# Transposing x1 by VectorE blocks and DRAM, and taking the incidence product in one pass

**Trace summary.** One profiled execution on the slowest core, in us unless ns is written; L12 is line 12 of the kernel. 1 busy time (PEld: TensorE's weight loads), 2 busy tenths in 40 slices (PEclk: granted clock), 3 DMA queues, 4 the chain that ended last, 5 costly groups with the idle time before them and its releaser, 6 DMA issues.

```text
span 462.9 us, 11865 instructions
## 1 busy us (share of the span) xinstructions
PE 453.1 (98%) x3378; PEld 428.8 (93%) x3378; DVE 368.5 (80%) x1237; ACT 282.6 (61%) x587; POOL 304.6 (66%) x523
## 2 busy tenths in 40 slices
PE   7999999999999999999999999999999999999994
PEld 7889999999999999999999999999999999999993
DVE  3897888777897877788877788877788887787965
ACT  3645655657655666755566755565765565764664
POOL 2475666776766776766686766676766677667654
PEclk9999999999999999999999999999999999999997
DMA  8430012221122221021221012211012211101012
GB/s 251 137 91 3 2 69 68 70 68 32 41 69 71 68 68 49 19 68 68 68 68 57 22 57 68 68 68 68 24 44 68 68 69 58 38 23 35 1 36 91
DMA packets 20191, 27.91 MB, mean 60 GB/s; under 512 B 2496, under 2 KB 11200, under 8 KB 20160
## 3 DMA queue, kind: packets, MB, share of 16 engines
q1 hardware_dynamic: 19872, 27.54, 18.3%
q10 hardware_dynamic: 288, 0.00, 0.0%
HBM read 19.14 MB, written 8.39 MB: 59 GB/s over the span
## 4 chain that ended last, share of the span: by engine, by line
PE 94%; DVE 2%; DMA 2%; SPq 1%; issue 1%; POOL 0%; ACT 0%; POOLq 0%; DVEq 0%; ACTq 0%
PE bank L330 19%; PE bank L331 19%; PE bank L332 19%; PE bank L406 12%; PE bank L466 6%; PE bank L477 6%; PE bank L382 6%; PE bank L430 3%; PE bank L373 3%; DMA b_half<-in_L_gnn_b_dram 2%; DVE ln_stats L907 0%; SPq L276 0%; DVE y_pre L1021 0%; DVE last_stats L1026 0%; SPq L287 0%
## 5 line engine op out<-in xcount | busy, mean ns | idle before, releaser
L654 ACT ACTIVATE h_relu<-h_pre 128x512 f32<-128x512 f32 x64 | 40.4, 632 | 98.2 <-DVE h_pre L938 97.7
L330 PE MATMUL bank<-w2g_hi,sh_hi 128*128 128x256 f32 x256 | 77.1, 301 | 0.5 <-issue 0.5
L1238 POOL TENSOR_TENSOR ln_rstd<-ln_ve,neg_half 128x2 f32<-128x2 f32 x95 | 67.6, 712 | 7.4
L331 PE MATMUL bank<-w2g_lo,sh_hi 128*128 128x256 f32 x256 | 71.7, 280 | 0.0
L332 PE MATMUL bank<-w2g_hi,sh_lo 128*128 128x256 f32 x256 | 71.5, 279 | 0.0
L953 DVE TENSOR_TENSOR sh_lo<-bank,sh_hi 128x512 fp32r<-128x512 f32 x64 | 44.1, 689 | 28.6 <-ACT sh_hi L668 28.6
L406 PE MATMUL bank<-s_mat,h_norm 128*128 128x128 f32 x512 | 63.0, 275 | 0.2 <-ACT h_norm L661 0.2
L1236 POOL TENSOR_TENSOR ln_ve<-ln_mv,eps_row 128x2 f32<-128x2 f32 x63 | 12.9, 206 | 73.5 <-DVE ln_mv L922 73.3
L406 PEld LDWEIGHTS bank<-s_mat,h_norm 128*128 128x128 f32 x512 | 60.0, 192 | 0.9 <-ACT h_norm L661 0.7
L661 ACT ACTIVATE h_norm<-h_relu,ln_shift,ln_rstd 128x512 f32<-128x512 f32 x64 | 48.9, 809 | 9.4 <-DVE ln_shift L946 9.4
L330 PE MATMUL bank<-w1T_hi,sx_hi 128*128 128x512 f32 x128 | 51.4, 401 | 0.0
(11 more groups left out here) (114 smaller groups left out, 1293.4 us busy)
## 6 DMA issues: line engine op xcount, KB each, us to landing
x_in<-in_x_dram SPq DMA_DIRECT2D x32, 256.0 KB, 2.7
out_dram<-y SPq DMA_DIRECT2D x31, 256.0 KB, 2.1
adj_in<-in_adj_dram SPq DMA_DIRECT2D x32, 128.0 KB, 2.7
adjT<-in_adj_dram SPq DMA_DIRECT2D x32, 128.0 KB, 2.5
w1T<-in_L_gnn_W_dram SPq DMA_DIRECT2D x2, 256.0 KB, 3.8
w2T<-in_L_gnn_W_dram SPq DMA_DIRECT2D x1, 512.0 KB, 6.9
wq<-in_L_gnn_Wq_dram SPq DMA_DIRECT2D x1, 258.0 KB, 4.0
wk<-in_L_gnn_Wk_dram SPq DMA_DIRECT2D x1, 258.0 KB, 5.4
```

The source lines that it names most:

```text
L330: pe.matmul(psum, hi, r_hi, start=start, stop=False)
L331: pe.matmul(psum, hi, r_lo, start=False, stop=False)
L1238: pool.tensor_tensor(rstd[:, :], ve[:, :], neg_half[:, :], ALU.pow).then_inc(rstd_done, 1)
```

**Starting point.**

| what | value |
|---|---|
| median of 3 | 464.95 us (464.87 to 465.19) |
| profiled execution, its own time | 464.74 us |
| its span | 462.9 us |
| TensorE matmul busy | 453.1 us (98%) |
| VectorE busy | 368.5 us (80%) |
| ScalarE busy | 282.6 us (61%) |
| GpSimd busy | 304.6 us (66%) |
| mean granted TensorE clock | 0.995 |
| DMA | 27.91 MB, mean 60 GB/s |

**Reference program.**

```python
# block 1: two convolutions that share H and w
H  = (adj != 0);  w = adj[0, :]
Dn = 1 / (H @ w);  Be = 1 / H.sum(axis=0)
conv(x, W, b) = Dn[:, None] * (H @ (Be[:, None] * (H.T @ (x @ W.T)))) + b
h  = layer_norm(relu(conv(x, W1, b1)), gamma, beta)     # 128 x 512
x1 = layernorm(x + conv(h, W2, b2) + x)                 # 128 x 256
# block 2: attention
q, k, v = x1 @ Wq.T + bq, x1 @ Wk.T + bk, x1 @ Wv.T + bv
p  = adj * exp(q @ k.T)
y  = layernorm(x1 + (p / p.sum(axis=1, keepdims=True)) @ v)
```

**Change tried.**

- x1 is no longer transposed by TensorE, except for the last two pairs. VectorE transposes it in blocks of 32x32 (`transpose_blocks`); one DMA stores the blocks to a DRAM buffer and four DMAs load them back, each partition group of 32 taking the blocks of its features. ScalarE and VectorE split the landed tile; the copy of x1T out of PSUM goes away for these pairs.
- x1 is normalised by ScalarE with a scale and a shift, where VectorE did it with a mean and a scale. GpSimd forms the shift.
- The incidence product takes H as fp32r and the weighted incidence as two fp32r halves (rounded part and rest) side by side, 260 columns in one product for each graph. ScalarE copies the second half out of PSUM and VectorE adds the two into `s_mat`. ScalarE rounds the first row and the edge degrees, GpSimd forms their rests.
- z of a pair comes one iteration later, values, scores and attention too, and the order within an iteration is another on every engine. The result is stored one iteration later (LAG 5 to 6).

```diff
-    LAG = 5
-
-    FIRST_AHEAD = 2
-    ATT_BEHIND = 3
+    LAG = 6
+
+    FIRST_AHEAD = 4
+    ATT_BEHIND = 5
+    BLOCKS, Q = P // 32, 32
...
-        hT = sb("hT", [P, G, C])
+        hT = sb("hT", [P, G, C], F32R)
...
-        hb = sb("hb", [P, G, C + 2])
+        be_parts = sb("be_parts", [P, G, 2], F32R)
+        hb = sb("hb", [P, G, 2, C + 2], F32R)
+        s_rest = sb("s_rest", [P, G, C + 2])
...
+        x1_blocks = sb("x1_blocks", [P, BLOCKS, DC, G, Q])
+        x1_dram = nc.dram_tensor("x1_dram", [RING, BLOCKS, Q, BLOCKS, G * DC * Q], F32, kind="Internal").ap()
+        x1T = sb("x1T", [P, RING, BLOCKS, DC, G, Q])
...
+        def by_pe(p):
+            return isinstance(p.lap, int) and p.number >= PAIRS - 2
...
+        def by_feature(t):
+            return t.rearrange("p a d g c -> p a (d g) c").rearrange("p a q c -> p q a c")
...
+            def store_x1(p):
+                s = p.slot
+                wait(sp, x1_blocked, p.number + 1)
+                sp.dma_start(x1_dram[s].rearrange("a r b e -> (a r) (b e)"),
+                             x1_blocks[:, :, :, :, :].rearrange("p b d g c -> p (b d g c)")).then_inc(x1_stored[s], 16)
+
+            def load_x1T(p):
+                s = p.slot
+                wait(sp, x1_stored[s], p.lap * 16 + 16)
+                for b in range(BLOCKS):
+                    sp.dma_start(x1T[b * Q:(b + 1) * Q, s].rearrange("p a d g c -> p a (d g c)"),
+                                 x1_dram[s].rearrange("a r b e -> r a b e")[:, :, b, :]).then_inc(x1T_landed[s], 16)
...
             def node_matrix(p):
...
+                    wait(pe, s_ready[1], p.back(1).number + 1)
                     for g in range(G):
                         wait(pe, hT_ready[g], p.number + 1)
-                        last = pe.matmul(b_first[:, g * (C + 2):(g + 1) * (C + 2)], hT[:, g, :], hb[:, g, :],
-                                         start=True, stop=True)
-                    last.then_inc(s_done, 1)
+                        if s_bank(p, g) is b_conv2[g]:
+                            wait(pe, u_ready[g], p.back(2).number + 1)
+                        pe.matmul(s_bank(p, g)[:, 0:2 * (C + 2)], hT[:, g, :], hb[:, g].rearrange("p s c -> p (s c)"),
...
             def iteration(p):
+                values(p.back(5))
+                scores(p.back(5))
                 sh(p.back(2), 1)
                 sh(p.back(2), 0)
-                x1_transposed(p.back(3))
-                attention(p.back(4))
-                out2(p.back(2), 1)
                 out1(p.back(1), 1)
                 out1(p.back(1), 0)
+                out2(p.back(2), 1)
                 out2(p.back(2), 0)
                 node_matrix(p)
-                z_transposed(p.back(3))
+                z_transposed(p.back(4))
+                attention(p.back(5))
                 sx(p, 0)
                 sx(p, 1)
-                values(p.back(3))
-                scores(p.back(3))
...
+            def first_row_rounded(p):
+                if p.exists():
+                    for g in range(G):
+                        wait(act, s_done[g], p.back(1).number + 1)
+                    wait(act, adj_landed[p.slot], p.lap * 16 + 16)
+                    act.activation(hb[:, :, 0, C:C + 1], adj_in[:, p.slot, :, 0:1], ACT.Copy).then_inc(w_hi_ready, 1)
+
+            def edge_degree_rounded(p):
+                if p.exists():
+                    wait(act, hb_ready, p.back(1).number + 1)
+                    wait(act, be_ready, p.number + 1)
+                    act.activation(be_parts[:, :, 0:1], be[:, :].unsqueeze(2), ACT.Copy).then_inc(be_hi_ready, 1)
+
+            def copy_s_rest(p):
+                if p.exists():
+                    for g in range(G):
+                        wait(act, s_ready[g], p.back(1).number + 1)
+                        wait(act, s_done[g], p.number + 1)
+                        act.activation(s_rest[:, g, :], s_bank(p, g)[:, C + 2:2 * (C + 2)], ACT.Copy).then_inc(s_rest_copied[g], 1)
...
+            def normalise_x1(p):
+                if p.exists():
+                    if by_pe(p.back(1)):
+                        wait(act, x1T_done, nth_by_pe(p.back(1)))
+                    else:
+                        wait(act, x1_blocked, p.back(1).number + 1)
+                    wait(act, x1_bv_ready, p.back(1).number + 1)
+                    wait(act, shift2, p.number + 1)
+                    for g in range(G):
+                        last = act.activation(x1[:, g, :], u[:, g, :], ACT.Identity, scale=ln2_rstd[:, g:g + 1],
+                                              bias=ln2_shift[:, g:g + 1])
...
+            def add_s(p, g):
+                if p.exists():
+                    wait(dve, resid_ready, p.back(RING).number + 1)
+                    wait(dve, shT_done[g], p.back(RING).number + 1)
+                    wait(dve, s_rest_copied[g], p.number + 1)
+                    dve.tensor_tensor(s_mat[:, p.slot, g, :], s_bank(p, g)[:, 0:C + 2], s_rest[:, g, :],
+                                      ALU.add).then_inc(s_ready[g], 1)
...
+            def transpose_blocks(p):
+                if p.exists():
+                    wait(dve, x1_stored[p.back(1).slot], p.back(1).lap * 16 + 16)
+
+                    wait(dve, scores_done, p.back(RING).number + 1)
+                    wait(dve, x1_ready, p.number + 1)
+                    for g in range(G):
+                        last = dve.transpose(x1_blocks[:, :, :, g, :],
+                                             x1[:, g, :].rearrange("p (d b c) -> p b d c", d=DC, b=BLOCKS))
...
+            def first_row_rest(p):
+                if p.exists():
+                    wait(pool, w_hi_ready, p.number + 1)
+                    for g in range(G):
+                        wait(pool, s_done[g], p.back(1).number + 1)
+                    pool.tensor_tensor(hb[:, :, 1, C:C + 1], adj_in[:, p.slot, :, 0:1], hb[:, :, 0, C:C + 1].bitcast(F32),
+                                       ALU.subtract).then_inc(w_ready, 1)
+
+            def edge_degree_rest(p):
+                if p.exists():
+                    wait(pool, be_hi_ready, p.number + 1)
+                    wait(pool, hb_ready, p.back(1).number + 1)
+                    pool.tensor_tensor(be_parts[:, :, 1:2], be[:, :].unsqueeze(2), be_parts[:, :, 0:1].bitcast(F32),
+                                       ALU.subtract).then_inc(be_lo_ready, 1)
 
             def edge_weights(p):
                 if p.exists():
-                    wait(pool, s_done, p.back(1).number + 1)
-                    for g in range(G):
+                    for g in range(G):
+                        wait(pool, s_done[g], p.back(1).number + 1)
                         wait(pool, hT_ready[g], p.number + 1)
-                    wait(pool, be_ready, p.number + 1)
-                    pool.tensor_tensor(hb[:, :, 0:C], hT[:, :, :], be[:, :].unsqueeze(2).to_broadcast([P, G, C]),
+                    wait(pool, be_lo_ready, p.number + 1)
+                    pool.tensor_tensor(hb[:, :, :, 0:C], hT[:, :, :].bitcast(F32).unsqueeze(2).to_broadcast([P, G, 2, C]),
+                                       be_parts[:, :, :].bitcast(F32).unsqueeze(3).to_broadcast([P, G, 2, C]),
                                        ALU.mult).then_inc(hb_ready, 1)
```

More of the change, by code:

```diff
@@ L233, in per_graph @@
             return [sem(f"{name}_g{g}") for g in range(G)]
-        s_done, x1T_done, zT_done = sem("s_done"), sem("x1T_done"), sem("zT_done")
+        s_done = per_graph("s_done")
+        x1_blocked, zT_done = sem("x1_blocked"), sem("zT_done")
+        x1_stored = [sem(f"x1_stored{s}") for s in range(RING)]
+        x1T_landed = [sem(f"x1T_landed{s}") for s in range(RING)]
         val_done, scores_done, att_done = sem("val_done"), sem("scores_done"), sem("att_done")
@@ L295, in iteration @@
             def iteration(p):
+                if p.back(3).exists() and not by_pe(p.back(3)):
+                    store_x1(p.back(3))
                 if p.back(-ADJ_AHEAD).exists():
                     load_adj(p.back(-ADJ_AHEAD))
+                if p.back(3).exists() and not by_pe(p.back(3)):
+                    load_x1T(p.back(3))
                 if p.back(LAG).exists():
@@ L301, in iteration @@
                     load_x(p.back(-X_AHEAD))
-                if p.back(1).exists():
-                    load_adj_again(p.back(1))
+                if p.back(2).exists():
+                    load_adj_again(p.back(2))
             load_adj(pair(0))
@@ L419, in out2, with wait_for_attn_bank @@
                     last.then_inc(out2_done[g], 1)
-            def x1_transposed(p):
[L422 to L428, removed]
-                        for g in range(G):
-                            last = pe.transpose(attn_bank(p)[:, (dc * G + g) * C:(dc * G + g + 1) * C],
-                                                x1[:, g, dc * P:(dc + 1) * P], ident[:, :])
-                    last.then_inc(x1T_done, 1)
+            def wait_for_attn_bank(p):
+                if has_own_bank(p):
```

(198 more changed lines are left out.)

445 lines of the change are left out of this document (210 added, 235 removed).

**Effect.** Slower: a run takes 0.51% more time than it did.

The changed kernel took 467.31 us (median of 20 runs, 464.71 to 468.67) against 464.91 us before. The ratio is 1.0051, 95% interval 1.0039 to 1.0063: slower by half a per cent, where 449 us had been forecast. The profiled execution took 468.19 us, with a span of 465.3 us.

A forecast was written before the change was run, and what follows sets the result against it. TensorE was taken to bound the steady part; losing 30 x 0.44 + 32 x 0.21, about 20 us, from the whole and giving back 3 to 4 us led to 449 us, 80% range 444 to 458.

The forecast's parts named there:

- 13.13 us for every pair: Steady part, TensorE's time for a pair of graphs: 13.78 - 0.44 - 0.21 = 13.13 us.
- The four transposes: Transposes of x1 on TensorE: they hold its chain for 0.44 us, and 30 of the 32 pairs lose them.
- an incidence product: TensorE: four pieces in 0.45 us become two single passes of about 0.12 us each, saving 0.21 us a pair.
- The sizes of VectorE's new work: Two block transposes about equal to the two normalisations replaced, plus two sums, some 0.5 us: about 11.8 us a pair.
- The rival named in the prediction: VectorE block transposes over 1 us each; VectorE passes 14 us a pair, kernel about 475 us; chance of slower 0.06.
- the rest must stay hidden: Other engines stay behind TensorE's 13.13 us a pair: VectorE about 11.8 us, GpSimd 10.5, ScalarE about 9.9.
- a few microseconds given back: Whole kernel: 3 to 4 us returned for a fuller VectorE, a head with less attention work and a longer tail.
- put this sum behind over 2 us of TensorE work: Copy, add, sx chain: the z and attention products stand in front of it, over 2 us of TensorE work.

**Why the prediction was wrong.**

**The main cause.** VectorE, not TensorE's work, decided the outcome: the change left it without slack, and its delays, hidden before, now reach TensorE. In the steady part the kernel before took 13.78 us a pair with TensorE never idle. The changed kernel takes 13.42 us in an ordinary pair and 14.7 us in the first of each lap of four; the forecast was 13.13 us for every pair. With the loop written out, so that VectorE no longer pauses 0.46 us at the start of a lap, the kernel took 459.66 us instead of 467.31. With GpSimd only held back so that it can't block VectorE's forming of x1T_lo (the rest of the transposed x1), it took 463.95 us, and the first pair of a lap 14.1 us.

**Where the time is.** The score products of the first pair and of the 27th lie 26 pairs apart. Between them, and in the rest of the profiled span (the head and the tail), each kernel took (us):

| kernel | 26 pairs | the rest |
|---|---|---|
| before | 358.6 | 104.3 |
| changed | 357.7 | 107.6 |
| loop written out | 350.7 | 107.3 |
| GpSimd held back | 353.8 | 107.9 |
| old incidence product, GpSimd held back | 355.9 | 105.5 |
| forecast, 26 x 13.13 | 341.4 | |

Of the 18.3 us between 449 and 467.3 us, 16.3 lie in the 26 pairs.

**What was right.** TensorE was seen to be the limit before. The four transposes do leave it (0.44 us a pair), and an incidence product does take 0.12 us: with x1T_lo formed from one operand, so that VectorE had 0.27 us less to do ahead of them, the two held TensorE for 0.24 us (that kernel, which leaves out the true rest of x1T, took 462.33 us). The sizes of VectorE's new work were about right too: a block transpose took 424 ns, where it had been put equal to the 411 ns of a normalisation of x1, and VectorE was busy for 11.9 us a pair (86.67 us of 100, times 13.78) where 11.8 us was forecast. The rival named in the prediction, block transposes of over 1 us that bring VectorE past 14 us a pair, did not happen; by its own sum, 11.8 us with 0.41 us for each, it would have taken about 1.5 us each.

**The step that failed** is the one after the sum: "the rest must stay hidden", with 11.8 us of VectorE in 13.13 us of TensorE taken as enough, and a few microseconds given back for it. Three things were left out of it.

- *Waits in VectorE's own order, and a new wait for it.* Busy time isn't all that fills an engine that works in order. In the changed kernel VectorE waits 0.54 us a pair for ScalarE, which now normalises x1 ahead of the transposes (11.9 us over 22 pairs), and 0.47 us for GpSimd's rstd (10.3 us over 22; 7.4 before). With its 11.9 us of work that makes 12.9 of 13.13 us. Behind these waits stands u, the sum that x1 is normalised from. The second incidence product, which used to share the bank of the first, now goes into the bank that u is read from and waits for u, which it didn't before. Even in an ordinary pair TensorE waits 0.14 to 0.19 us for it. The rest of the 0.3 us between 13.42 and 13.13 us came with the new order of the products: from start to start, `sh`, `out1`, `out2` and the attention together hold TensorE for 8.44 us in an ordinary pair, 8.28 before. Why they do is open.
- *Lost slack at sx_lo*, the rest of S x that `out1` multiplies. Before, VectorE formed sx_lo at 205.49 us and TensorE used it from 211.31 us. In the new order the transposes, the attention and one half of `out2` no longer stand between `sx` and `out1`, and sx_lo, begun at 302.63, is used from 303.42. A pause of 0.46 us at the lap start becomes a wait of 0.65 us in one pair of four. The kernel before has a loop of the same length and shows no such pause; its VectorE waited 1.9 us a pair for other engines (41.8 us over 22), so a delay of this size had room. Moving sx_lo alone to an earlier place made it worse (470.13 us), as the steps behind it then came too late.
- *The access to SBUF that VectorE and GpSimd share.* x1T_lo used to take one operand from PSUM and took 657 to 692 ns in every pair. It now takes both from SBUF: 679 ns where it starts ahead of GpSimd's operation, and 1.50 us where GpSimd started 0.10 us ahead. The Trainium skill states this in SBUF — State Buffer, section SBUF: two separate sides: the pair of ports is an exclusive lock, and a VectorE operation with two SBUF inputs and a GpSimd one that reads SBUF exclude each other, so that whichever starts first keeps it for the whole instruction. The trace agrees in both directions (VectorE 0.68 to 1.50 us, GpSimd 1.05 to 1.46 us), though the loser is late by a little less than what the other had left: 0.82 of 0.95 us, and 0.41 of 0.57. The same page of the Trainium skill, section Who interferes with whom, counts tensor_scalar among the operations that can take the shared pair, where its operands meet the conditions of a two-port mode; with x1T_lo in that form it took 0.41 us alone and up to 1.28 us otherwise.

How dear the meeting can be was shown by accident. With the incidence product put back in fp32, which takes work from VectorE, ScalarE and GpSimd, GpSimd came 0.17 us ahead of x1T_lo and stayed ahead in nearly all pairs: x1T_lo took 1.62 us on average, and the kernel 488.73 us. With one wait that holds GpSimd back it took 463.52 us.

**The two halves of the change.** With GpSimd held back in both, the kernel with the one-pass product took 463.95 us and that with the old product 463.52 us, where the forecast had 32 x 0.21 = 7 us for the product. In the 26 pairs it does give 2.1 us (353.8 against 355.9), and it loses 2.4 us in the rest of the span (107.9 against 105.5). In the first 60 us TensorE waits 1.9 us there for the new sum on VectorE, and 1.4 us for a sh_lo where it waits 0.7 us with the old product; and the granted clock was 0.96 from 20 to 60 us, against 1.00. The prediction had put this sum behind over 2 us of TensorE work, which holds in the steady part and not in the head. These are one profiled execution each.

The other half, the transposes off TensorE and the new order, bought little over 1 us against 464.8 us before. The forecast had 13 us for the transposes. With the old product and GpSimd held back, VectorE is busy for 82.8 us of 100, hardly more than before, and still an ordinary pair takes 13.59 us, where 13.34 was forecast, and the first of a lap 14.14. In such an ordinary pair the incidence products hold TensorE for 0.54 us, against 0.36 before (starts 250.46 and 251.00, 311.97 and 312.33), as u is done only at 250.64. TensorE is never seen to wait for the loads from DRAM, so the trip itself lies off the path. How much of the loss is due to the block transposes, to the normalisation on ScalarE, or to the new order and bank, no run separates.

**The head and the tail.** The changed kernel takes 107.6 us outside the 26 pairs against 104.3 before, though it has less work there too. In the first 60 us TensorE did 53.65 us of work (16.12 + 37.53) against 56.66 us before (17.11 + 39.55), partly at a lower granted clock: 0.94 in the first 20 us, against 1.00. Giving back 3 to 4 us for the head, the tail and VectorE together was too little, by about 2 us in the head and tail alone. With the loop written out the kernel was still 10.7 us above the forecast (459.66 us against 449), and 9.3 of them lie in the 26 pairs (350.7 against 341.4).

**What to carry to other kernels.**

When work is moved off a saturated engine, follow the receiving engine in its order and not by its busy share: list for each step that the saturated engine waits for how long before its use it is done, and subtract from that the new waits, a pause at the start of each lap of a hardware loop, and what an exclusion can add. Ask too whether a result that needs a new bank brings a wait that wasn't there. Here an engine at 82% with a result 5 us early hid its delays, and at 87% with the same result 0.1 us early it passed them on. When an operand of VectorE moves from PSUM to SBUF, look at what GpSimd does at that moment, and if they can meet, order them by a wait: here one added wait was worth 3.4 us in one kernel and 25 us in another.

**What the runs showed of the hardware.**

- VectorE's tensor_tensor over 128x512 fp32 with both operands in SBUF takes 0.68 us alone and 1.50 us when GpSimd began a tensor_tensor on SBUF 0.10 us before it; 0.2 us of shift between the two decided which of them pays (1.50 us for VectorE, or 1.46 us instead of 1.05 for GpSimd).
- In the changed kernel VectorE pauses 0.46 to 0.54 us at the start of four laps out of five (0.22 us at the first), with nothing in the profile that it waits for. Written out in full, the kernel shows no such pause and no slow pair in the stretch shown. The kernel before, in whose order VectorE waits for others 1.9 us a pair, shows no pause either.
- Two fp32r products of 260 columns hold TensorE for 0.24 us back to back, and for 0.43 us if the second waits for a semaphore that comes late.
- VectorE transposes 128x256 fp32 in 32x32 blocks in 0.42 us, and a 256 KB store to DRAM and its four loads of 64 KB land in 2.0 us each (medians); no engine is seen to wait for the loads.
